# A recurrent cell step in a new order, with scores from stacked parts

## The diff under test

Scores: q and k are split into high and low parts, written to DRAM and read back as stacks of 96 partitions for each head: k as (high, low, high), q as (high, high, low). One matmul of 128 columns per head then gives what three products gave; the block-diagonal q goes. The gate behind the cell's norm is two operations in place of three. The gate chain of step n+1 is cut in two (sums; rows) and its first part stands at the head of VectorE's step n; the exponents of step n+1 are made behind the last weighting of step n; x's turned parts have a slot for each parity, and x of step n+2 is turned earlier. The output h of chunk 0 is evacuated on ScalarE behind the exponentials of chunk 0 of step n+1. The diff, cut to its core:

```diff
@@ sync
+            def write_parts(n, split, parts, scratch, written):
+                sp.wait_ge(S[split], n.count(1, 1))
+                sp.dma_start(scratch.rearrange("i p t -> p i t"), as_f32(parts[:, :, :, :]).rearrange("p i g t -> p i (g t)"))\
+                    .then_inc(S[written], 16)
+            def read_stack(n, order, stack, scratch, written, stacked):
+                sp.wait_ge(S[written], n.count(16, 16))
+                for i, part in enumerate(order):
+                    sp.dma_start(as_f32(stack[i * DK:(i + 1) * DK]).rearrange("p j g t -> p j (g t)"),
+                                 scratch[part].rearrange("(j p) t -> p j t", p=DK)).then_inc(S[stacked], 16)
+            def restack(n):
+                write_parts(n, "q_lo_done", q_parts, q_scratch, "q_written")
+                read_stack(n, (0, 1, 0), k_stack, k_scratch, "k_written", "k_stacked")
+                read_stack(n, (0, 0, 1), q_stack, q_scratch, "q_written", "q_stacked")
+            def write_k(n):
+                write_parts(n, "k_lo_done", k_parts, k_scratch, "k_written")
             def step(n, res, ln):
                 if res:
                     spread_d(n + 1)
+                    write_k(n + 1)
                 if ln:
                     sp.wait_ge(S["turned"], (n + 1).count(2, 2))
                     load_ln(n + 3)
+                if res:
+                    restack(n + 1)
@@ gpsimd, step
+                h_rstd_of(n, 0)
                 spread(n, 0)
-                h_rstd_of(n, 0)
@@ scalar, step (ahead)
-                decay_weights(n, 0, 0)
                     q_evac(n + 1)
                     q_round(n + 1)
-                decay_weights(n, 0, 1)
                     k_evac(n + 1)
-                for g in range(G):
-                    decay_weights(n, 1, g)
                     v_evac(n + 1, 0)
+                    e_cols(n + 1)
                     og_evac(n + 1, 0)
-                    e_cols(n + 1)
                     og_finish(n + 1, 0)
-                    q_spread(n + 1)
+                    turn(n + 2)
                     v_evac(n + 1, 1)
                     e_d_evac(n + 1)
-                    q_spread_low(n + 1, (0, 1))
+                    for g in range(G):
+                        decay_weights(n + 1, 0, g)
                 hot_evac(n, 0)
-                    q_spread_low(n + 1, (2, 3))
-                    turn(n + 2)
+                    for g in range(G):
+                        decay_weights(n + 1, 1, g)
                     og_evac(n + 1, 1)
                     og_finish(n + 1, 1)
                 hot_evac(n, 1)
                     gate_tanh(n + 2)
@@ vector
             def gate_chain(n):
...
+                assert links[0] == D_SUMMED
+            def gate_rows(n):
+                links, link = chained(n, D_SUMMED)
+                link(nc.vector.tensor_tensor(rows[0:H, 1:TOK + 1], gate[:, 1], d_sum[:, :], ALU.subtract))
                 for c in range(2):
                     t = slice(c * C, (c + 1) * C)
                     last = (c + 1) * C - 1
-                    link(nc.vector.tensor_scalar(rows[64:64 + H, t], rows[0:H, t], d_sum[:, last:last + 1], None, ALU.add))
+                    link(nc.vector.scalar_tensor_tensor(rows[64:64 + H, 1 + c * C:1 + (c + 1) * C], gate[:, 1, t], d_sum[:, last:last + 1],
+                                                        d_sum[:, t], ALU.add, ALU.subtract))
             def exponents(n, g):
                 dve.wait_ge(S["d_wide_loaded"], n.count(16, 16))
+                dve.wait_ge(S["a_done"], n.count(4))
             def gated(n, c):
+                nc.vector.scalar_tensor_tensor(h[:, :], h[:, :], h_mv[:, 0:1], ogw[:, c], ALU.subtract, ALU.mult)\
+                    .then_inc(S["h_scaled_done"], 1)
...
-                nc.vector.tensor_scalar(h[:, :], h[:, :], h_mv[:, 0:1], h_rstd[:, 0:1], ALU.subtract, ALU.mult)\
...
-                nc.vector.tensor_tensor(h[:, :], h[:, :], ogw[:, c], ALU.mult).then_inc(S["h_scaled_done"], 1)
...
-                nc.vector.tensor_tensor(ho[:, :], h[:, :], ogb[:, c], ALU.add).then_inc(S["ho_done"], 1)
+                nc.vector.scalar_tensor_tensor(ho[:, :], h[:, :], h_rstd[:, 0:1], ogb[:, c], ALU.mult, ALU.add)\
+                    .then_inc(S["ho_done"], 1)
@@ tensor
             def scores(n, c, g):
                 pe.wait_ge(S["a_done"], n.count(4, 2 * c + g))
-                pe.wait_ge(S["q_bd_done"], n.count(2 * HG, 2 * HG))
-                pe.wait_ge(S["k_lo_done"], n.count(1, 1))
+                pe.wait_ge(S["k_stacked"], n.count(48, 48))
+                pe.wait_ge(S["q_stacked"], n.count(48, 48))
                 s = slice(c * C, (c + 1) * C)
-                product(s_b[:, :], [(k_hi[:, n.parity, g, s], k_lo[:, n.parity, g, s], q_bd_hi[:, g, c].rearrange("p h t -> p (h t)"),
-                                     q_bd_lo[:, g, c].rearrange("p h t -> p (h t)"))]).then_inc(S["s_done"], 1)
+                for j in range(HG):
+                    last = nc.tensor.matmul(s_b[:, j * C:(j + 1) * C], k_stack[:, j, g, s], q_stack[:, j, g, s], start=True, stop=True)
+                last.then_inc(S["s_done"], 1)
@@ tensor, step
                     v_proj(f, 0)
+                    turn_rows(f)
                 numerator(n, 0)
...
                     og_proj(f, 0)
-                    turn_rows(f)
                 scores(n, 1, 1)
+                if ln_ahead:
+                    turn(n + 2)
...
                 turn_h(n, 0)
-                if ln_ahead:
-                    turn(n + 2)
```

More of the change, by code:

```diff
@@ L560, in mlstm_phase @@
         x_res, y_out = weights["out_buffer"][:, 0:2], weights["out_buffer"][:, 2:4]
-        xt_hi, xt_lo = sb("xt_hi", [P, KD, TOK], F32R), sb("xt_lo", [P, KD, TOK], F32R)
+        xt_hi, xt_lo = sb("xt_hi", [P, 2, KD, TOK], F32R), sb("xt_lo", [P, 2, KD, TOK], F32R)
         stats, mv, veps, rstd = sb("stats", [P, 2, 6]), sb("mv", [P, 2, 2]), sb("veps", [P, 2]), sb("rstd", [P, 2])
         q_s = sb("q_s", [P, G, TOK])
-        q_hi, q_lo = sb("q_hi", [P, G, TOK], F32R), sb("q_lo", [P, G, TOK], F32R)
-        q_bd_hi, q_bd_lo = sb("q_bd_hi", [P, G, 2, HG, C], F32R), sb("q_bd_lo", [P, G, 2, HG, C], F32R)
-        q_d = sb("q_d", [P, 2, G, TOK])
+        q_parts, k_parts = sb("q_parts", [P, 2, G, TOK], F32R), sb("k_parts", [P, 2, G, TOK], F32R)
+        q_stack, k_stack = sb("q_stack", [3 * DK, HG, G, TOK], F32R), sb("k_stack", [3 * DK, HG, G, TOK], F32R)
+        q_scratch, k_scratch = (nc.dram_tensor(f"cell_{k}_scratch", [2, HG * DK, G * TOK], F32, kind="Internal").ap() for k in "qk")
+        q_d = sb("q_d", [P, G, TOK])
         k_t = sb("k_t", [P, G, TOK])
-        k_hi, k_lo = sb("k_hi", [P, 2, G, TOK], F32R), sb("k_lo", [P, 2, G, TOK], F32R)
         k_w = sb("k_w", [P, 2, 2, H * DK])
@@ L572, in mlstm_phase @@
         og = sb("og", [P, D])
[L573 to L577, removed]
+        rows = sb("rows", [96, TOK + 1])
+        m_run = rows[32:32 + H]
+        gate, d_sum = sb("gate", [32 + H, 2, TOK])[32:32 + H], sb("d_sum", [32 + H, TOK])[32:32 + H]
+        zero_tile, keep_m_tile = sb("zero", [32 + H, 1]), sb("keep_m", [32 + H, 1])
+        zero, keep_m = zero_tile[32:32 + H], keep_m_tile[32:32 + H]
         cols = sb("cols", [P, 2, 2, ROWS])
@@ L601, in mlstm_phase @@
             e_done wt_done s_done a_done n_done den_step h_done c_done keep_c_done keep_c_turned bd_done
-            h_stats_raw h_stats_done h_veps_done h_rstd_done h_norm_done h_scaled_done ho_done
-            hot_mm hot_hi_done hot_lo_done y_mm y_done res_loaded q_bd_done"""
+            h_stats_raw h_stats_done h_veps_done h_rstd_done h_scaled_done ho_done
+            hot_mm hot_hi_done hot_lo_done y_mm y_done res_loaded
+            q_written k_written q_stacked k_stacked"""
         S = {k: sem(k) for k in names.split()}
         ln_loaded = [sem("ln_loaded0"), sem("ln_loaded1")]
-        CHAIN = 12
+        CHAIN = 11
         D_SUMMED = 8
-        MADE = 8
+        MADE = 7
         OUT_PARTS = range(staging.first_of("out"), staging.behind("out"))
@@ L665, in _ @@
             spread_d(At(0, 0))
+            write_k(At(0, 0))
+            restack(At(0, 0))
             with sp.Fori(0, NS // 2 - 2) as pair:
@@ L736, in _, with turn @@
         def _(act):
-            def turn(n, first=False):
-                if not first:
-                    act.wait_ge(S["og_mm"], n.count(2))
+            def turn(n):
                 for b in range(2):
                     act.wait_ge(S["turned"], n.count(2, b + 1))
-                    nc.scalar.activation(xt_hi[:, 2 * b:2 * b + 2], xt_bank[b][:, :], ACT.Copy).then_inc(S["xt_hi_done"], 1)
+                    nc.scalar.activation(xt_hi[:, n.parity, 2 * b:2 * b + 2], xt_bank[b][:, :], ACT.Copy).then_inc(S["xt_hi_done"], 1)
             def gate_tanh(n):
@@ L752, in q_evac @@
                 act.wait_ge(S["q_mm"], n.count(1, 1))
+                act.wait_ge(S["q_d_done"], n.count(1))
```

(143 more changed lines are left out.)

14 lines of the change are left out of this document (6 added, 8 removed).

## The program it belongs to

```python
i_pre = soft_cap(x @ Wi.T + bi)
f_pre = soft_cap(x @ Wf.T + bf)
def step(carry, inp):
    C, n, m = carry
    q_t, k_t, v_t, i_t, f_t = inp
    m_new = jnp.maximum(f_t + m, i_t)
    f_act = jnp.exp(f_t + m - m_new)
    i_act = jnp.exp(i_t - m_new)
    C = f_act[..., None, None] * C + i_act[..., None, None] * (k_t[..., :, None] * v_t[..., None, :])
    n = f_act[..., None] * n + i_act[..., None] * k_t
    qs = q_t * qk_scale
    num = jnp.einsum('bhk,bhkv->bhv', qs, C)
    qn = jnp.einsum('bhk,bhk->bh', qs, n)
    denom = jnp.maximum(jnp.abs(qn), jnp.exp(-m_new)) + 1e-06
    return ((C, n, m_new), num / denom[..., None])
...
h_norm = (h - mu) * jax.lax.rsqrt(var + EPS) * ln_w + ln_b
y = (jax.nn.sigmoid(o_preact) * h_norm) @ Wout.T
...
x = x + 0.5 * ffn(layernorm(x))
x = x + cell(layernorm(x))
x = x + 0.5 * ffn(layernorm(x))
```

## The kernel as it stood

| | us |
|---|---|
| time, median of 3 (2197.64 to 2201.27) | 2200.0 |
| the profiled execution: time / span | 2198.09 / 2196.3 |
| TensorE (PE) busy | 2110.7 (96%) |
| VectorE (DVE) busy | 1665.8 (76%) |
| ScalarE (ACT) busy | 1367.5 (62%) |
| GpSimd (POOL) busy | 566.3 (26%) |
| sums re-read to 32 partitions, 64 KB: issue to landing, median | 2.0 |
| sums re-read to all partitions, 1024 KB: issue to landing, median | 4.6 |

### Profiler output for the unedited kernel

The page is one execution under the profiler, slowest core; times in us unless marked ns, Lnnn a source line. Parts: engine busy times, 40 slices in busy tenths (PEclk is TensorE's granted clock), DMA queues, the critical chain, the costliest instruction groups (busy, mean ns, idle before and its releaser), DMA issues. The chain is left out here.

```text
span 2196.3 us, 36739 instructions
## 1 busy us (share of the span) xinstructions
PE 2110.7 (96%) x11968; PEld 1750.5 (80%) x11968; DVE 1665.8 (76%) x3223; ACT 1367.5 (62%) x2635; POOL 566.3 (26%) x657
## 2 busy tenths in 40 slices
PE   6999999998999999999999999999996899999998
PEld 4888888876788888888888888888885688888886
DVE  7777777775878787878787878787876777777775
ACT  5877777784555555545455555555553677777776
POOL 3222122211323232323232323232322222222110
PEclk9999999999999999999999999999998999999999
DMA  4211111222222222222222221212122121121111
GB/s 153 91 67 67 62 72 76 78 86 88 82 74 85 75 83 76 82 79 79 79 79 85 73 86 72 92 66 91 67 87 72 68 77 77 76 76 59 67 45 58
DMA packets 57102, 170.70 MB, mean 78 GB/s; under 512 B 6272, under 2 KB 14992, under 8 KB 45024
## 3 DMA queue, kind: packets, MB, share of 16 engines
q1 hardware_dynamic: 51552, 160.26, 20.3%
q10 hardware_dynamic: 5328, 9.52, 1.3%
q0 software_dynamic: 176, 0.34, 0.0%
HBM read 119.50 MB, written 50.59 MB: 77 GB/s over the span
## 5 line engine op out<-in xcount | busy, mean ns | idle before, releaser
L396 DVE TENSOR_TENSOR ffn_h_lo<-ffn_hb,ffn_h_hi 128x512 fp32r<-128x512 f32 x512 | 353.0, 690 | 149.8 <-ACT ffn_h_hi L316 143.7
L312 ACT ACTIVATE ffn_hb<-ffn_hb,w_b 128x512 f32<-128x512 f32 x512 | 339.0, 662 | 85.3 <-PE ffn_hb L431 69.7
L316 ACT ACTIVATE ffn_h_hi<-ffn_hb 128x512 fp32r<-128x512 f32 x512 | 306.3, 598 | 16.2
L807 ACT ACTIVATE cell_wt<-cell_wt,cell_cols 128x128 f32<-128x128 f32 x512 | 159.8, 392 | 116.7 <-DVE cell_wt L975 116.7
L705 POOL TENSOR_TENSOR cell_state_bd<-cell_state,w_head_mask 128x260 f32<-128x260 f32 x128 | 89.8, 722 | 285.7 <-DVE cell_state L1009 282.1
L1144 PE MATMUL cell_wb<-vo_hi,cell_xt_hi 128*128 128x512 f32 x384 | 156.6, 408 | 0.7 <-ACT cell_og L787 0.7
L1145 PE MATMUL cell_wb<-vo_hi,cell_xt_lo 128*128 128x512 f32 x384 | 150.9, 393 | 0.0
L1146 PE MATMUL cell_wb<-vo_lo,cell_xt_hi 128*128 128x512 f32 x384 | 150.5, 392 | 0.0
L982 DVE TENSOR_TENSOR cell_a<-cell_s_b,cell_wt 128x512 f32<-128x512 f32 x128 | 88.6, 692 | 81.3 <-PE cell_s_b L1146 67.0
L276 POOL TENSOR_TENSOR ffn_xb<-x_first,w_b_half 128x512 f32<-128x512 f32 x64 | 86.7, 1383 | 233.4 <-DVE out_buffer L363 224.6
L787 ACT ACTIVATE cell_og<-cell_wb 128x512 f32<-128x512 f32 x32 | 19.2, 599 | 204.9 <-PE cell_wb L1146 204.9
(11 more groups left out here) (200 smaller groups left out, 6103.5 us busy)
## 6 DMA issues: line engine op xcount, KB each, us to landing
cell_d_wide<-cell_d_scratch SPq DMA_DIRECT2D x32, 1024.0 KB, 4.6
x_after_ffn<-out_buffer SPq DMA_DIRECT2D x16, 1024.0 KB, 3.9
x_first<-x_after_ffn SPq DMA_DIRECT2D x32, 512.0 KB, 5.4
out_buffer<-x_after_ffn SPq DMA_DIRECT2D x32, 512.0 KB, 4.0
x_after_cell<-out_buffer SPq DMA_DIRECT2D x32, 512.0 KB, 3.0
out_x<-out_buffer SPq DMA_DIRECT2D x16, 1024.0 KB, 3.9
ffn_x_odd<-in_x SPq DMA_DIRECT2D x8, 1024.0 KB, 4.9
cell_e_d<-cell_d_scratch SPq DMA_DIRECT2D x128, 64.0 KB, 2.0
```

Of the source, the lines that this page charges most:

```text
L312: nc.scalar.activation(bank[:, :], bank[:, :], ACT.Gelu_apprx_tanh, bias=b1[:, j:j + 1]).then_inc(gelu_done, 1)
L316: nc.scalar.activation(h_hi[:, j % RING], bank[:, :], ACT.Copy).then_inc(h_hi_done, 1)
L396: nc.vector.tensor_tensor(h_lo[:, j % RING], h_bank[j % RING][:, :], as_f32(h_hi[:, j % RING]), ALU.subtract)\
L807: last = nc.scalar.activation(wt[:, g, j, c], wt[:, g, j, c], ACT.Exp, bias=cols[:, n.parity, c, r:r + 1])
```

## Expected

The prediction took TensorE to bound the cell stage. It summed 35 us at the scores and 8 at the gates to 43 us, gave back some 9, and forecast 2166 us, with 2125 to 2215 as the range.

## Measured

Slower: a run takes 1.1% more time than it did.

The changed kernel takes 2224.64 us (median of 4, 2220.47 to 2228.35) against 2199.83 us: a ratio of 1.0113, 95% interval 1.0092 to 1.0134. It is slower by about 25 us. The profiled execution took 2225.95 us, with a span of 2224.1 us.

A forecast was written before the change was run, and what follows sets the result against it.

The forecast's parts named there:

- TensorE bounds the cell: Cell stage: TensorE was taken as the limit, busy for 38.40 of 39 us in the middle of it.
- VectorE and ScalarE have slack: Cell stage: less work on VectorE and ScalarE was to pay only through TensorE's waits.
- Scores, a group from 0.69 to 0.42 us, 35 us in all: Scores on TensorE: four 128-column matmuls replace three 512-column products, 0.27 us less per group, four groups a step, 32 steps.
- Half of the gates' wait of 0.48 us won, 8 us: Gates on TensorE: turning x earlier removes the wait for its low part, 15 us over 32 steps; half counted.
- for that, and for new stalls where h's evacuation now stands behind eight exponentials on ScalarE, I give back some 9 us: Allowance of some 9 us for stacks ahead of the first step's scores and for h's evacuation waiting on ScalarE.
- The strongest way to slower, narrow fp32r matmuls at the plain fp32 rate, about 2224 us: Scores on TensorE: a group would take 0.87 us, scores cost 23 us more; chance of slower overall 0.25.
- The stacks' way through DRAM should hide: q and k through DRAM: both leave VectorE long before the next step's scores, so hidden except ahead of the first step.

## Review

### Why the prediction was wrong

The main cause of the measured 2224.64 us: in the new order VectorE makes q's low part and the next exponents while GpSimd makes the two output-gate products, and is held up by them. q's low part grows from 0.66 to 1.76 us and the two exponents from 2.35 to 3.43 us, together 2.2 us, in a queue that ends with h's low part, the last operand that TensorE's output product needs. TensorE then waits 1.8 us in every step ahead of that product, and in 22 of 29 steps it runs at the lower clock behind the wait, which costs another 1.6 us. With the two gate products cut to 8 columns, and order and transfers unchanged (the other columns' part of the computation left out), the wait was 0.21 us, the clock stayed full and the kernel took 2140.79 us. With the full computation and the exponents moved behind the second h's low part it took 2147.60 us (below: the exponents late), and with the full computation and the first gate products moved later on GpSimd 2177.98 us.

Point by point:

- *"TensorE bounds the cell"*: right before the change, and right after it wherever the wait is gone (993 of 1000 us busy with the exponents late). In the changed kernel VectorE's queue ended later than TensorE's work once a step.
- *"VectorE and ScalarE have slack"*: true of the whole step (VectorE was busy for 31.87 of 39 us before, and for 31.26 after), and not true of the stretch that counts: from 1006.09 to 1016.3 us VectorE ran without a pause, and h's low part stood near the end of it.
- *Scores, a group from 0.69 to 0.42 us, 35 us in all*: right in direction, and measured at 0.39 us for three of the four groups of a step and 0.50 for one. In the kernel before, the four took 0.69, 0.70, 0.80 and 0.84 us, so the saving on TensorE is nearer 1.36 us a step than 1.08. Put into the old order by themselves the stacks brought only 20 us (2179.49 us): there the fourth group still took 0.84 us, since the product behind it waited for ScalarE, and the gates still waited 0.48 us.
- *Half of the gates' wait of 0.48 us won, 8 us*: of the right kind, and too small: the gates start without a wait in the changed kernel.
- *"for that, and for new stalls where h's evacuation now stands behind eight exponentials on ScalarE, I give back some 9 us"*: this step failed. The prediction looked for the stall on ScalarE, which had h's high part ready 2.05 us before VectorE took up the low part. It put nothing down for VectorE's operations growing beside GpSimd's, and nothing for the clock. The changed kernel against the one with the exponents late shows the price of the new stall: 77 us in place of 9. A step of 37.40 us on average stands against one of 34.67: 1.5 us of it is the longer wait (36.19 in the steps with the full clock), 1.2 us the clock (1.6 us in 22 of 29 steps); 2.73 us over 29 steps is 79 us.
- *The strongest way to slower, narrow fp32r matmuls at the plain fp32 rate, about 2224 us*: the time is that of the measurement, the reason is not. Four matmuls of 128 columns took 0.39 us, not 0.87. The agreement is chance.
- *The stacks' way through DRAM should hide*: it did. No wait of TensorE on a stack shows in the middle of the cell (600 to 1600 us), and VectorE's rows did not grow with the transfers: with the stacks put into the old order q's low part took 0.66 us while the DMA engines were 81% busy.

The gains were sized too small, if anything: the kernel with the exponents late has all that the change brings but their place, and is 52 us faster than before, where 43 were forecast ahead of the 9 given back. The rows agree: 1.36 us at the scores and 0.48 at the gates make 1.84 us, and the step fell by 1.77 us (36.44 to 34.67). No run has the gates' gain alone.

The Trainium skill (page "SBUF — State Buffer", section "Who interferes with whom") says that a VectorE instruction with two SBUF inputs contends with a GpSimd instruction that reads SBUF, that whichever issues first holds the shared ports and the other fully blocks, and that DMA does not contend with engines. The traces here agree: q's low part, issued at 1006.69, ended at 1008.45, 0.66 us (its own length) after about 1007.8, when GpSimd's first product ended (1007.90); then GpSimd's second product took 1.72 us in place of 1.29, and the first exponents waited for that. With the stacks in the old order q's low part kept its 0.66 us while the DMA engines were busy.

What the clock does with the wait is read from the rows: the steps differ by 1.6 us, all of it behind the wait. Why 7 of 29 steps with the same wait kept the full clock stays open. The Trainium skill ("TensorE: Matmul & The Clock Gate", part 1) names the same two levels, 1.2 and 2.4 GHz, set by how busy TensorE has lately been; the window behind the wait, at 0.52, agrees with the lower one.

### What to carry to other kernels

Moving an operation up on one engine also moves up what another engine was waiting for: before reordering, list what starts earlier on GpSimd, and which VectorE operations that read SBUF then run beside it, those with two SBUF inputs first; price those with the time they are held up, not with their rows of before. A row that already differs between two places of the same step, as 0.69 and 0.99 us did here, is the sign to look for. Ahead of a product that TensorE must not wait for, count the whole queue of the engine that makes its last operand, not the engine that makes the first one. Where TensorE is 98% busy, as here, a wait is to be priced with the clock that may fall behind it: here 1.8 us of wait cost up to 3.4.

### What the hardware showed that was not expected

- A wait of 1.78 us with the same length and the same work ahead of it lowered TensorE's clock in 22 of 29 steps and not in 7. The shorter waits of 0.21 and 1.14 us in one step, with GpSimd's first gate products moved later, left the granted clock at 1.00 over the middle of the cell.
- Four fp32r matmuls of 128 columns, each with its own weights of 96 x 128, took 0.39 us, 0.10 us apart, where one fp32r matmul of 512 columns takes 0.23 us and one of 256 columns 0.11, from one start to the next. So a matmul of 128 columns cost nearly as much as one of 256, almost twice as much per column; the group of four streams 512 columns where the three products streamed 1536, and took 0.39 us where they took 0.69.
- On VectorE q's low part grew by 1.1 us beside GpSimd's products while no DMA packet moved (1006.69 to 1008.45 us), and not at all with the DMA engines 81% busy in the kernel with the stacks alone.
- Not every VectorE operation grew beside GpSimd, and those that did were not only the ones with two SBUF inputs. With the exponents late, x's low parts, which read one side from PSUM, took their usual 1.27 us beside GpSimd's second gate product (1006.62 to 1007.89). In the kernel before, adding a constant to 128x8 elements, with one input, took 0.96 us in place of 0.17 beside GpSimd's first gate product (at 1032.18).
